# Slice attention logits two tiles ahead of the sums, and the second layer's relation weights loaded among the gathers

## The chip, the cores and the metric

The program runs on one core of a Trainium2 chip. The time is in microseconds (us) of device time, from one launch to its end; the median of three runs of the kernel before is 1000.19 us. A core has a matrix engine (TensorE, PE in the profile), a vector engine (VectorE, DVE), an activation engine (ScalarE, ACT), GpSimd (POOL), and SyncE (SP), which here only waits and issues transfers. Each works through its own queue in order; semaphores tie them together. Sixteen DMA engines carry the transfers of all queues.

## The reference, cut to what matters

Eight residual steps on x of 625 nodes by 256 features, each on the layer norm of x: a relational graph layer, a gated mixture of 8 experts, a Chebyshev graph layer, slice attention, a weighted graph layer, a mixture of 16 experts, a graph layer with edge features, and a binary tree of 255 nodes. Two of them matter here.

```python
# step 1: relational graph layer, twice, 8 relations, 10000 edges
xW = einsum('ni,rio->rno', x, W)            # relation table, 8 x 625 rows
msg = xW[edge_type, src]                    # one row for each edge
agg = segment_sum(msg, dst, num_segments=625)
h = agg + x @ self_w + b                    # layer one: relu(h); layer two: out
...
# step 4: slice attention, 8 heads of 64, 64 slices each
slice_weights = softmax((x_mid @ W_slice + b_slice) / temp, axis=-1)
slice_norm = slice_weights.sum(axis=2)
slice_token = einsum('bhnc,bhng->bhgc', fx_mid, slice_weights)
slice_token = slice_token / (slice_norm[..., None] + 1e-05)
# attention of the 64 slices of a head among themselves -> out_slice
out_x = einsum('bhgc,bhng->bhnc', out_slice, slice_weights)
```

## The kernel before, in words

The 625 nodes lie in 5 tiles of 125 rows (`NT`, `P`), the 10000 edges in 80 chunks of 125 (`CH`), sorted by destination. The order on each engine is the order in which its block of code is written; nothing is scheduled automatically.

*Relational layers.* For each tile TensorE turns the features (`table_rows`) and multiplies them by pairs of relation weights (`table_pairs`). ScalarE copies each pair out of PSUM (L748) and stores it to the relation table in HBM (L751, two transfers for a pair, 120 and 5 partitions). Layer one uses the weights `RW1`, layer two `RW2`, which is a view of `later_w`. When all rows are stored (L651), GpSimd gathers one chunk of 125 rows after the other from the table into `MSG` (L662). Eight semaphores (`LANES`) take the landings in turn, and a gather waits for the one eight before it. SyncE waits for the landings in order (L479) and counts them on in `msg_landed` (L480). In the same loop it issues a load of later weights after every second chunk (L482). Meanwhile TensorE counts edges (`counts`, L1045 and L1048), and then sums the messages tile by tile (`sums`, L1055) from one-hot matrices that VectorE writes (L1786 to L1792). The counts come in the order tile 1, 2, 3, 4, 0, the last together with the sums of tile 0. Before the counts TensorE and ScalarE load the chunk range of each tile into registers. Between the sums of layer one TensorE computes the table of layer two, for which it waits on `rel2_in`, all four loads of `RW2`.

The loads of `RW2` are four transfers of 512 KB. SyncE issues them at L454, when TensorE has turned and multiplied the last tile of layer one's table (`rows_turn(1, 0)` on `turn_mm`), ahead of the loop over landings.

*Slice attention.* For each tile t:
- TensorE computes the logits of 512 slices (`slice_logits`, four matmuls of 128x512 in the trace, L999, since `rowprod` is a helper) into bank 6 + t mod 2. It waits for `slice_biased`, the sign that VectorE has read the bank of tile t - 2.
- VectorE adds the bias (L2076), takes the maximum (L2078) and subtracts it (L2080); ScalarE takes the exponential (L872); VectorE sums (L2085), inverts (L2087) and multiplies (L2089, `slice_weighted`).
- TensorE, in `slice_sums`, waits for `slice_weighted`, turns the weights (L1369), which ScalarE copies out (L876), and adds the weighted sums to four banks (L1372).

VectorE's order is logits 0, logits 1, then weights t and logits t + 2 in turn. ScalarE's is exponentials 0, 1, then exponential t + 2 and copy t. After the last tile VectorE starts on the sums at L2105.

Of the kernel before, what the change touches and what calls it, by code (L numbers as in the profile page):

```python
# [24 lines left out]
R = 8  # L25
# [44 lines left out]
def build(nc, a, out, stop=99):  # L70
    v, pe, act, pool, sp = nc.vector, nc.tensor, nc.scalar, nc.gpsimd, nc.sync
# [7 lines left out]
    with ExitStack() as ctx:  # L79
# [5 lines left out]
        def sem(name):  # L85
            if name not in sems:
                sems[name] = ctx.enter_context(nc.semaphore(name))
            return sems[name]
# [48 lines left out]
        RW2 = later_w[:].rearrange("p (r k d) -> p r k d", r=R, k=KD)  # L137
# [221 lines left out]
        def rows_turn(layer, t):  # L359

            return R // 2 * NT * layer + NT * layer + (5 * t if layer else max(0, 5 * t - 4))
# [35 lines left out]
        def yslot(t, base):  # L397

            return PS[0:P, base + t // 2, (t % 2) * D:(t % 2) * D + D]
# [21 lines left out]
        def _(_sp):  # L421
# [6 lines left out]
            def relations(w, q):  # L428
                return w.rearrange("r (p k) n -> p r k n", k=KD)[:, 2 * q:2 * q + 2]
# [17 lines left out]
            if stop > 0:  # L447
                ev = a["edge_attr_64"].rearrange("(c p) f -> p c f", p=P)
                sp.wait_ge(sem("turn_mm"), rows_turn(0, 2))
                for p0, p1 in ((0, SPLIT), (SPLIT, P)):  # L450
                    sp.dma_start(EA[p0:p1, 0:CH, :], ev[p0:p1]).then_inc(sem("attr_in"), 16)
                sp.wait_ge(sem("turn_mm"), rows_turn(1, 0))
                for q in range(R // 2):
                    sp.dma_start(RW2[:, 2 * q:2 * q + 2], relations(a["L0_gnn_W2"], q)).then_inc(sem("rel2_in"), 16)  # L454

            later = [
                (wg0[:], feat(a["L0_ffn_Wg"])), (wg2[:], feat(a["L2_ffn_gate_w"])),
# [14 lines left out]
            if stop > 0:  # L472

                sp.wait_ge(sem("bd_zeroed"), 1)
                for layer in range(2):
                    weights = (later, reused)[layer]
                    for c in range(CH):
                        n = layer * CH + c
                        sp.wait_ge(sem(f"gathered{n % LANES}"), 16 * (n // LANES + 1))  # L479
                        sp.sem_inc(sem("msg_landed"), 1)  # L480
                        if c % 2 and c // 2 < len(weights):
                            sp.dma_start(*weights[c // 2]).then_inc(sem("weights_in"), 16)  # L482
                    sp.sem_inc(sem("msg_landed"), CHP - CH)
# [481 lines left out]
        def _(_t):  # L965
            edges = EdgePasses()

            def rows(j=0):
                return slice(j * P, j * P + P)
# [26 lines left out]
            def rowprod(dst, w, t, n=None, start=True, stop_=True):  # L996

                for k in range(KD):
                    last = pe.matmul(dst, XT[:, k, rows(t)], w[:, k, :] if n is None else w[:, k, n],  # L999
                                     start=start and k == 0, stop=stop_ and k == KD - 1, skip_group_check=True)  # L1000
                return last
# [352 lines left out]
            if stop > 3:  # L1354
                features(4, XAk)

                def slice_logits(t):

                    if t >= 2:
                        pe.wait_ge(sem("slice_biased"), t - 1)  # L1360
                    rowprod(PS[0:P, 6 + t % 2, :], slice_w, t).then_inc(sem("logit_mm"), 1)

                def slice_sums(t):

                    pe.wait_ge(sem("slice_weighted"), t + 1)
                    if t >= 2:
                        pe.wait_ge(sem("swt"), t - 1)
                    for m in range(HP):
                        last = pe.transpose(PS[:, 4 + t % 2, rows(m)], SW[:, t, m * 128:m * 128 + 128], ident[0:P, 0:P])  # L1369
                    last.then_inc(sem("swt_mm"), 1)  # L1370
                    for m in range(HP):
                        last = pe.matmul(PS[:, m, 0:D + 1], SW[:, t, m * 128:m * 128 + 128], XA[:, t, :],  # L1372
                                         start=(t == 0), stop=(t == NT - 1), skip_group_check=True)
                    return last
# [1 line left out]
                slice_logits(0)  # L1376
                slice_logits(1)
                for t in range(NT):
                    last = slice_sums(t)
                    if t + 2 < NT:  # L1380
                        slice_logits(t + 2)
                last.then_inc(sem("attn_mm"), 1)

                pe.wait_ge(sem("swt"), NT)
# [2 lines left out]
                for m in range(HP):  # L1387
# [6 lines left out]
                    last = pe.transpose(PS[0:1, 6, m * 128:m * 128 + 128], UN[:, m, D:D + 1], ident[:])  # L1394
# [3 lines left out]
                for m in range(HP):  # L1398
                    c = slice(m * 128, m * 128 + 128)
                    for k in range(KD):  # L1400
                        pe.matmul(PS[:, 7, c], wfx[:, k, c], UNT[:, k, c], start=(k == 0), stop=False, skip_group_check=True)
                    last = pe.matmul(PS[:, 7, c], bfx[0:1, c], mass[:, c], start=False, stop=True, skip_group_check=True)
# [3 lines left out]
                for m in range(HP):  # L1406
                    last = pe.matmul(PS[:, m // 2, (m % 2) * 128:(m % 2) * 128 + 128], QK, STT[:, m, :], start=True, stop=True, skip_group_check=True)
# [9 lines left out]
                for m in range(HP):  # L1417
                    last = pe.matmul(PS[:, 4, m * 128:m * 128 + 128], KST[:, m, :], STT[:, m, :], start=True, stop=True, skip_group_check=True)
# [4 lines left out]
                for m in range(HP):  # L1423
                    last = pe.transpose(PS[:, 5 + m // 2, (m % 2) * 128:(m % 2) * 128 + 128], ABD[:, m, :], ident[:])
# [7 lines left out]
                for t in range(NT):  # L1432
                    for m in range(HP):
                        last = pe.matmul(PS[0:P, 3 + t, 0:D], SWT[:, m, rows(t)], ZS[:, m, :], start=(m == 0), stop=(m == HP - 1))
                    last.then_inc(sem("attn_out_mm"), 1)
            if stop > 4:
                features(5)
                for t in range(NT):
                    last = rowprod(yslot(t, 3), w2T, t)
# [6 lines left out]
            if stop > 6:  # L1446
                features(7)
                for t in range(NT):
                    last = rowprod(yslot(t, 3), l3w, t)
# [6 lines left out]
            if stop > 7:  # L1456
# [4 lines left out]
                for k in range(KD):  # L1461
                    pe.transpose(PS[:, 3, k * 256:k * 256 + 128], w1rk[:, 0, k, :], ident[:])
                    last = pe.transpose(PS[:, 3, k * 256 + 128:k * 256 + 255], w1rk[0:127, 1, k, :], ident[0:127, 0:127])
# [3 lines left out]
                for t in range(NT):  # L1467
                    last = rowprod(yslot(t, 4)[:, 0:NODES], w1T, t, n=slice(0, NODES))
# [3 lines left out]
                for t in range(NT):  # L1472
# [5 lines left out]
                    last = pe.matmul(place, upper_b[0:P, 0:P], LB[:, t, :], start=False, stop=True, skip_group_check=True)  # L1478
# [3 lines left out]
                for o in range(2):  # L1482
                    for t in range(NT):
                        last = pe.matmul(PS[:, 7, o:o + 1], TM[:, t, o * 128:o * 128 + 128], ones[:, 0:1],
                                         start=(t == 0), stop=(t == NT - 1), skip_group_check=True)
# [3 lines left out]
                for k in range(KD):  # L1489
                    for bank, c0, c1 in bank_pair(3 + 2 * k):  # L1490
                        for t in range(NT):
                            last = pe.matmul(PS[:, bank, 0:c1 - c0], XNk[:, t, k, :], PERM[:, t, c0:c1],  # L1492
                                             start=(t == 0), stop=(t == NT - 1), skip_group_check=True)
# [9 lines left out]
                for o in range(2):  # L1503
                    for t in range(NT):
                        last = pe.transpose(PS[0:128 - o, 2 * o + t // 4, rows(t % 4)], CXI[:, t, o * 128:o * 128 + 128 - o], ident[0:P, 0:P])
# [3 lines left out]
                for t in range(NT):  # L1509
                    for o in range(2):  # L1510
                        last = pe.matmul(yslot(t, 0), COT[0:128 - o, o, rows(t)], b2s[0:128 - o, o, :], start=(o == 0), stop=(o == 1))
# [7 lines left out]
                for o in range(2):  # L1519
                    last = pe.matmul(PS[:, 7, 20:20 + NT], ones_b[:], present_b[:, o, :], start=(o == 0), stop=(o == 1), skip_group_check=True)  # L1520
                last.then_inc(sem("tree_products"), 1)

                for bank, c0, c1 in bank_pair(3 + 2 * 0):
                    for t in range(NT):
                        last = pe.matmul(PS[0:128, bank, 0:c1 - c0], CXI[:, t, 0:128], PERM[:, t, c0:c1],
                                         start=(t == 0), stop=(t == NT - 1), skip_group_check=True)
# [3 lines left out]
                for t in range(NT):  # L1530
                    bank = (7, 0, 1)[t // 2]
                    for o in range(2):
                        last = pe.matmul(PS[0:1, bank, (t % 2) * STEPS:(t % 2) * STEPS + STEPS], nodecol[:, o:o + 1], SO[:, t, o, :],
                                         start=(o == 0), stop=(o == 1), skip_group_check=True)
                last.then_inc(sem("tree_products"), 1)

                for bank, c0, c1 in bank_pair(3 + 2 * 1):
                    for t in range(NT):
                        last = pe.matmul(PS[0:127, bank, 0:c1 - c0], CXI[:, t, 128:NODES], PERM[:, t, c0:c1],
                                         start=(t == 0), stop=(t == NT - 1), skip_group_check=True)  # L1540
# [4 lines left out]
                for t in range(NT):  # L1545
                    for o in range(2):
                        last = pe.matmul(PS[0:P, t, 0:STEPS], COS[0:128 - o, o, rows(t)], SO[0:128 - o, t, o, :], start=(o == 0), stop=(o == 1))
# [760 lines left out]
```

## Time and profile before

| | us |
|---|---|
| median of three runs | 1000.19 |
| lowest and highest of them | 993.45, 1001.88 |
| the profiled execution | 990.62 |
| its span, first to last instruction | 988.8 |
| TensorE (PE) busy | 823.8 (83%) |
| VectorE (DVE) busy | 464.3 (47%) |
| GpSimd (POOL) busy | 291.2 (29%) |
| ScalarE (ACT) busy | 242.0 (24%) |

The span is that of one profiled execution; 1.8 us lie around it. An engine's share is an average over all stages. The chain of waits is followed back from the last instruction: at each step to what released it, or to the instruction ahead of it on its engine. A granted clock of 1.00 is TensorE's full 2.4 GHz, 0.5 is 1.2 GHz.

### The profile page before, as it was taken

Reading aid. Unit: us, or ns where it says so; the run is one execution under the profiler, and the core shown is the slowest. Engines: PE = TensorE matmul, PEld = TensorE weight load, DVE = VectorE, ACT = ScalarE, POOL = GpSimd, SP = SyncE. Lnnn points to the kernel's source line nnn. Section 1 sums busy time; section 2 is a strip of 40 time slices with the busy share of each in tenths; the row PEclk is TensorE's granted clock in tenths of the full one; section 3 lists DMA queues with packets and bytes.
Section 4 is the critical chain, followed back from the end, with each engine's and each line's share of the span. In section 5 each row is a group of like instructions: output and inputs, shape, how many; then the busy total and the mean of one; then the engine's idle time right before and its main releaser. Section 6 shows DMA issues by size and latency. Waiting matters only on the chain.

```text
span 988.8 us, 17628 instructions
## 1 busy us (share of the span) xinstructions
PE 823.8 (83%) x4264; PEld 683.4 (69%) x4264; DVE 464.3 (47%) x1435; ACT 242.0 (24%) x697; POOL 291.2 (29%) x293
## 2 busy tenths in 40 slices
PE   4849999989999977988976787389838598999994
PEld 3748887767799666977854566289726475888884
DVE  5118763246554654235573346522264423455552
ACT  2314321238977023320020221023210211000000
POOL 3038788418788604530000000235500003010000
PEclk9969999999999979998997888599968789899998
DMA  6955435536333306960000001499610002899993
GB/s 192 216 175 132 117 90 128 149 79 170 86 85 83 81 22 225 355 190 1 1 1 0 1 1 27 130 314 335 231 52 1 0 1 62 291 307 317 311 303 103
DMA packets 102144, 132.58 MB, mean 134 GB/s; under 512 B 34049, under 2 KB 67790, under 8 KB 102098
## 3 DMA queue, kind: packets, MB, share of 16 engines
q1 hardware_dynamic: 54143, 69.13, 22.6%
q0 software_dynamic: 25536, 32.09, 12.8%
q10 hardware_dynamic: 22418, 30.82, 9.9%
q8 instruction: 19, 0.31, 0.1%
q14 instruction: 28, 0.22, 0.1%
HBM read 114.96 MB, written 16.87 MB: 133 GB/s over the span
## 4 chain that ended last, share of the span: by engine, by line
PE 59%; DVE 10%; POOL 8%; DMA 8%; issue 6%; DVEq 3%; ACT 3%; SPq 1%; ACTq 0%; POOLq 0%; PEldq 0%
PE PS L999 25%; POOL arena L662 8%; PE PS L1045 6%; PE PS L1055 5%; PE PS L1285 4%; PE PS L1244 4%; PE PS L1233 4%; DMA relation_table<-arena 2%; DMA arena<-in_L_ffn_w 2%; DMA arena<-moe_token_rows,arena 1%; PE PS L1372 1%; DVE bst L1588 1%; PE PS L1492 1%; DVE XN L1580 1%; ACT arena L763 1%
## 5 line engine op out<-in xcount | busy, mean ns | idle before, releaser
L662 POOL DMA_INDIRECT arena<-relation_table,GI x160 | 195.9, 1224 | 136.1 <-issue 136.1
L999 PE MATMUL PS<-arena,XT 128*125 128x256 f32 (+1 forms) x788 | 184.3, 396 | 9.4 <-DMA arena<-in_L_ffn_w2s 3.9
L999 PEld LDWEIGHTS PS<-arena,XT 128*125 128x125 f32 x788 | 152.0, 194 | 39.4 <-issue 15.6
L1045 PE MATMUL PS<-arena 125*125 125x313 bf16 x720 | 127.4, 305 | 8.6 <-ACT arena L763 6.3
L593 POOL DMA_INDIRECT arena<-moe_token_rows,arena x41 | 40.8, 994 | 262.8 <-issue 197.9
L1786 DVE TENSOR_SCALAR arena<-io,EF 125x625 bf16<-125x625 f16 x180 | 78.8, 438 | 73.5 <-PE PS L1055 31.4
L1045 PEld LDWEIGHTS PS<-arena 125*125 125x125 bf16 x720 | 90.2, 138 | 29.9 <-ACT arena L763 12.5
L2273 DVE SCALAR_TENSOR_TENSOR arena<-PS,arena 125x256 f32<-125x256 f32 x152 | 73.7, 485 | 67.2 <-PE PS L999 61.0
L1055 PE MATMUL PS<-arena 125*125 x360 | 99.8, 393 | 3.3 <-DVE arena L1792 2.7
L763 ACT ACTIVATE arena<-arena,WP 125x125 bf16<-125x125 f32 x270 | 84.7, 390 | 16.5 <-DVE arena L1788 15.1
L1055 PEld LDWEIGHTS PS<-arena 125*125 125x125 f32 x360 | 59.0, 187 | 19.0 <-issue 14.4
L999 PE MATMUL PS<-later_w,XT 128*125 128x256 f32 (+1 forms) x260 | 62.7, 402 | 5.0 <-ACT XT L737 4.0
L1233 PE MATMUL PS<-arena 128*128 128x128 f32 x496 | 63.0, 284 | 3.1 <-DMA arena<-in_L_ffn_w 2.2
L1233 PEld LDWEIGHTS PS<-arena 128*128 128x128 f32 x496 | 61.4, 200 | 5.6 <-ACT arena L824 2.8
L999 PEld LDWEIGHTS PS<-later_w,XT 128*125 128x125 f32 x260 | 51.5, 200 | 14.5 <-issue 4.8
L1244 PE MATMUL PS<-arena 128*128 128x256 f32 x248 | 59.2, 382 | 2.4 <-ACT arena L824 2.1
L1285 PE MATMUL PS<-arena,graph 125*125 125x256 f32 x250 | 56.0, 381 | 3.9 <-DVE arena L2173 2.1
L1792 DVE TENSOR_SCALAR arena<-io,EF 125x125 f32<-125x125 f16 x102 | 31.3, 323 | 55.9 <-PE PS L1055 50.8
L701 ACT ACTIVATE std<-mv,eps 125x1 f32<-125x1 f32 x45 | 13.1, 294 | 180.8 <-DVE mv L1590 180.8
L824 ACT ACTIVATE arena<-PS,b1T 128x128 f32<-128x128 f32 x124 | 35.1, 369 | 87.6 <-PE PS L1233 87.5
L1285 PEld LDWEIGHTS PS<-arena,graph 125*125 125x125 f32 x250 | 46.5, 188 | 12.7 <-DVE arena L2173 2.5
L1244 PEld LDWEIGHTS PS<-arena 128*128 128x128 f32 x248 | 44.9, 191 | 8.1 <-ACT arena L824 2.4
(446 smaller groups left out, 936.2 us busy)
## 6 DMA issues: line engine op xcount, KB each, us to landing
arena<-in_L_ffn_w2s SPq DMA_DIRECT2D x76, 256.0 KB, 4.2
arena<-in_L_ffn_w2s ACTq DMA_DIRECT2D x76, 256.0 KB, 4.0
arena<-in_L_ffn_w SPq DMA_DIRECT2D x36, 512.0 KB, 6.4
arena<-in_L_ffn_W SPq DMA_DIRECT2D x26, 512.0 KB, 6.5
relation_table<-arena ACTq DMA_DIRECT2D x40, 240.0 KB
arena<-relation_table,GI POOLq DMA_INDIRECT x160, 4.2
graph<-in_edge_attr SPq DMA_DIRECT2D x1, 2400.0 KB
arena<-moe_expert_rows SPq DMA_DIRECT2D x10, 240.0 KB
```

Source lines behind the costliest of these rows:

```text
L593: pool.indirect_dma_start(out=XB[:, b, :], out_offset=None, in_=token_rows[tag], in_offset=bass.IndirectOffsetOnAxis(ap=rows, axis=0)).the ...
L662: pool.indirect_dma_start(out=MSG[:, c, :], out_offset=None, in_=tables[layer], in_offset=bass.IndirectOffsetOnAxis(ap=GI[:, c:c + 1], axi ...
L763: last = act.activation(OHB[:, b, i, 0:P], OHF[:, b, :], ACT.Copy, scale=WP3[:, i, bass.ds(c + b, 1)])
L824: act.activation(HT[:, b, m, :], hidden_slot(b, m), func, bias=b1T[:, bass.ds(e * MH + (b1off + m), 1)]).then_inc(sem("hidden"), 1)
L999: last = pe.matmul(dst, XT[:, k, rows(t)], w[:, k, :] if n is None else w[:, k, n], start=start and k == 0, stop=stop_ and k == KD - 1, sk ...
L1045: last = pe.matmul(PS[0:P, bank, 0:c1 - c0], OHB[:, b, i, 0:P], OHS[:, b, c0:c1], start=False, stop=False, skip_group_check=True)
L1055: return pe.matmul(acc, OHF[:, b, :], MSG[:, bass.ds(c, 1), :], start=False, stop=False, skip_group_check=True)
L1233: last = pe.matmul(hidden_slot(b, m), W1[:, b, k, m * 128:m * 128 + 128], XBT[:, b, k, :], start=(k == 0), stop=(k == KD - 1), skip_group_ ...
L1244: last = pe.matmul(PS[:, 5 + b, 0:D], HT[:, b, m, :], W2[:, b, m, :], start=(m == 0), stop=(m == MH - 1))
L1285: last = pe.matmul(dst, mat[:, j, rows(i)], rhs(j), start=(j == 0), stop=stop_ and j == NT - 1, skip_group_check=True)
L1786: v.tensor_scalar(OHS[:, b, 0:N], io16[:], EF[:, 0, col], None, ALU.is_equal)
L2273: v.scalar_tensor_tensor(out=own, in0=PS[0:P, u, 0:D], scalar=CL[:, t, bass.ds(i * TU + u, 1)], in1=own, op0=ALU.mult, op1=ALU.add).then_i ...
```

## The change

In SyncE's block the four loads of `RW2` and the wait ahead of them are taken out. Each load is now issued in the loop over the landings of layer one, behind the landings of chunks 0, 2, 4 and 6. In TensorE's block the logits of tile t + 2 are written ahead of the sums of tile t. Nothing else differs.

```diff
@@ -449,9 +449,6 @@
                 sp.wait_ge(sem("turn_mm"), rows_turn(0, 2))
                 for p0, p1 in ((0, SPLIT), (SPLIT, P)):
                     sp.dma_start(EA[p0:p1, 0:CH, :], ev[p0:p1]).then_inc(sem("attr_in"), 16)
-                sp.wait_ge(sem("turn_mm"), rows_turn(1, 0))
-                for q in range(R // 2):
-                    sp.dma_start(RW2[:, 2 * q:2 * q + 2], relations(a["L0_gnn_W2"], q)).then_inc(sem("rel2_in"), 16)
 
             later = [
@@ -478,6 +475,9 @@
                         n = layer * CH + c
                         sp.wait_ge(sem(f"gathered{n % LANES}"), 16 * (n // LANES + 1))
                         sp.sem_inc(sem("msg_landed"), 1)
+                        if layer == 0 and c % 2 == 0 and c // 2 < R // 2:
+                            q = c // 2
+                            sp.dma_start(RW2[:, 2 * q:2 * q + 2], relations(a["L0_gnn_W2"], q)).then_inc(sem("rel2_in"), 16)
                         if c % 2 and c // 2 < len(weights):
                             sp.dma_start(*weights[c // 2]).then_inc(sem("weights_in"), 16)
                     sp.sem_inc(sem("msg_landed"), CHP - CH)
@@ -1376,9 +1376,9 @@
                 slice_logits(0)
                 slice_logits(1)
                 for t in range(NT):
-                    last = slice_sums(t)
                     if t + 2 < NT:
                         slice_logits(t + 2)
+                    last = slice_sums(t)
                 last.then_inc(sem("attn_mm"), 1)
```

TensorE in slice attention before, as written: L999 are the logits of a tile (two rows each here, one for each half of the features), L1369 the turned weights, L1372 the sums.

```order
L999 MATMUL PS<-arena,XT 125x512 x4
L1369 MATMUL PS<-ident,arena 128x125 x4
L1372 MATMUL PS<-arena 128x257 x4
L999 MATMUL PS<-arena,XT 125x512 x2
L1369 MATMUL PS<-ident,arena 128x125 x4
L1372 MATMUL PS<-arena 128x257 x4
L999 MATMUL PS<-arena,XT 125x512 x2
L1369 MATMUL PS<-ident,arena 128x125 x4
L1372 MATMUL PS<-arena 128x257 x4
L999 MATMUL PS<-arena,XT 125x512 x2
```

The same engine and place in the change.

```order
L999 MATMUL PS<-arena,XT 125x512 x6
L1369 MATMUL PS<-ident,arena 128x125 x4
L1372 MATMUL PS<-arena 128x257 x4
L999 MATMUL PS<-arena,XT 125x512 x2
L1369 MATMUL PS<-ident,arena 128x125 x4
L1372 MATMUL PS<-arena 128x257 x4
L999 MATMUL PS<-arena,XT 125x512 x2
L1369 MATMUL PS<-ident,arena 128x125 x4
L1372 MATMUL PS<-arena 128x257 x4
L1369 MATMUL PS<-ident,arena 128x125 x4
```

Three tiles' logits instead of two stand ahead of the first sums, and the last two tiles' sums follow each other.

SyncE's transfers from the edge attributes to the first later weights, the difference (`later_w` is `RW2`; L480 and L482 are in the loop over landings).

```order
 L451 DMA graph<-in_edge_attr 120x80x64
 L451 DMA graph<-in_edge_attr 5x80x64
-L454 DMA later_w<-in_L_gnn_W 128x2x512 x4
+L480 DMA later_w<-in_L_gnn_W 128x2x512
 L482 DMA wg<-in_L_ffn_Wg 128x16
+L480 DMA later_w<-in_L_gnn_W 128x2x512
 L482 DMA wg<-in_L_ffn_gate_w 128x32
+L480 DMA later_w<-in_L_gnn_W 128x2x512
 L482 DMA wout<-in_L_ffn_W_out 128x4x256
+L480 DMA later_w<-in_L_gnn_W 128x2x512
 L482 DMA l3w<-in_L_gnn_weight 128x512
```

The four loads leave the place behind the edge attributes and alternate with the first four later weights, each behind a gather's landing.

## Rows read from the trace of the kernel before

**Rows 1.** The page's first line.

```profile
span 988.8 us, 17628 instructions
```

**Rows 2.** Chain of waits, slice attention: start us, length us, what.

```profile
509.97 3.59 PE PS L999 x4
...
519.66 0.74 PE PS L1369 x4
520.40 3.32 PE PS L1372 x8
523.73 1.73 PE PS L999 x4
525.48 0.69 DVE arena L2076
...
529.41 0.65 PE PS L1369 x4
530.06 3.06 PE PS L1372 x8
533.12 2.10 PE PS L999 x4
...
548.93 1.09 PE PS L1369 x4
550.02 3.43 PE PS L1372 x8
553.46 0.83 PE PS L1369 x4
554.29 1.77 PE PS L1372 x8
556.08 0.16 DVE arena L2105
```

**Rows 3.** Waits of VectorE and TensorE, 509.9 to 556.2: us, times, longest.

```profile
DVE arena L2076 <- PE PS L999: 20.6, 4, 5.9
...
PE PS L1369 <- DVE arena L2089: 16.3, 4, 4.4
```

**Rows 4.** Timeline, VectorE, the last tile's weights.

```profile
549.82 0.69 DVE L2089 TENSOR_TENSOR arena<-arena 125x512 f32<-125x512 f32 x1
```

**Rows 5.** Busy time by stretch: PE, PEld, DVE, ACT, POOL, granted clock, DMA.

```profile
520.00:523.50 3.50, 3.50 (x11) 2.85 (x10) 0.00 (x0) 0.00 (x0) 0.00 (x0) 0.51 0.00 0
523.50:530.30 6.80, 2.83 (x11) 1.46 (x11) 3.56 (x6) 1.09 (x2) 0.00 (x0) 1.00 0.00 0
```

**Rows 6.** Chain of waits, last table stores and first gather.

```profile
57.61 6.30 DMA relation_table<-arena
...
65.08 1.39 POOL arena L662
```

**Rows 7.** Timeline, edge layers: table stores, first gathers, TensorE.

```profile
57.26 0.72 ACTq L751 DMA_DIRECT2D relation_table<-arena  x2
...
70.19 0.83 PE L1037 MATMUL PS<-zeros 125*125 125x313 bf16 x3 [12.46 <-issue]
...
151.95 7.14 PE L999 MATMUL PS<-later_w,XT 128*125 128x256 f32 x32 [0.55 <-ACT XT L737]
...
215.03 0.71 ACTq L751 DMA_DIRECT2D relation_table<-arena  x2
...
218.64 1.21 POOL L662 DMA_INDIRECT arena<-relation_table,GI  x1 [31.63 <-issue]
```

**Rows 8.** Waits of TensorE, 150 to 356 us.

```profile
PE PS L1055 <- SPq L480: 0.2, 1, 0.2
```

**Rows 9.** Chain of waits, the last gather that it lists in layer one.

```profile
163.08 4.17 DMA arena<-relation_table,GI
```

**Rows 10.** Transfers by issue: engine, count, size, median us to landing.

```profile
later_w<-in_L_gnn_W SPq DMA_DIRECT2D x4, 512.0 KB, 6.9
```

**Rows 11.** Busy time by stretch, columns as in rows 5.

```profile
61.00:65.00 4.00, 0.00 (x0) 0.00 (x0) 0.00 (x0) 0.00 (x0) 0.00 (x0) 0.50 1.03 390
```

## The prediction

> **What bounds the kernel now.** I read the totals first, then the chain of waits, and then, for the two places that the change touches, the waits, the timeline and the busy time by stretch. Look in the totals for the span only: 988.8 us [rows 1]. Shares of busy time over a program of some fifteen stages say little about two of them.
>
> *Slice attention.* Here the chain of waits hands over from engine to engine: TensorE turns and sums tile 0 (0.74 and 3.32 us), multiplies the logits of tile 2 (1.73), VectorE starts on them at 525.48, and TensorE goes on with tile 1 at 529.41 [rows 2]. From 519.66 to 529.41 is 9.75 us, and the same pattern comes three times (to 548.93). What is to be seen is that nothing overlaps: VectorE waits for TensorE before the logits of a tile, 20.6 us in four waits, and TensorE waits for VectorE before a tile's sums, 16.3 us in four waits [rows 3]. Two engines in turn, neither busy, so a reordering can pay its full length.
>
> *Edge layer one.* Before the gathers the chain follows the last stores of the relation table: 6.30 us of landing from 57.61, and the first gather at 65.08 [rows 6]. From there it lists one gather after another up to the one at 163.08, whose landing (4.17 us) releases TensorE [rows 9]. That reads as if 98 us were gather-bound. The wait list corrects it: from 150 us to the end of both edge layers TensorE waited for gathers once, for 0.2 us [rows 8]. The chain merely followed the last release; TensorE's own work arrived at that place only 0.2 us earlier.
>
> **Edit 1: the logits of tile t+2 go ahead of the sums of tile t.** No instruction is added or removed. TensorE's order becomes L0 L1 L2 S0 L3 S1 L4 S2 S3 S4 (L logits, S transposes and sums); VectorE's and ScalarE's stay: logits of 0 and 1, weights of 0, then logits of 2, weights of 1, and so on. I walk through it from the moment that is the same in both, TensorE's start on S0 at 519.66, when the weights of tile 0 are ready [rows 2].
> - L2 needs only the logits bank of tile 0 freed by the bias addition, which is over before the 519.66 mark by several us, so it runs in TensorE's idle time ahead of S0 and costs nothing; should that cover be gone it costs 1.73 us, as in [rows 2].
> - VectorE, which now finds L2 ready, does logits of 2 and weights of 1 at once. That pair takes 529.41 − 525.48 = 3.9 us [rows 2], so the weights of 1 are ready at 523.5.
> - TensorE: S0 to 523.73, as now. L3 takes the place that L2 had: 523.73 to 525.48. S1 follows without a wait, at the last tile's price of 0.83 + 1.77 = 2.6 us [rows 2]: to 528.1. L4: to 529.8.
> - VectorE: logits of 3 and weights of 2 from 525.48 to 529.4; logits of 4 and weights of 3 from 529.8 to 533.7; weights of 4, without logits ahead, take 550.51 − 548.88 = 1.6 us (end of the row in [rows 4]; 548.88 is just ahead of TensorE's 548.93 in [rows 2]): to 535.3.
> - TensorE: S2 529.8 to 532.4; S3 waits for the weights of 3, 533.7 to 536.4; S4 to 539.0.
>
> VectorE now starts on the sums at 556.08 [rows 2], then at 539.0: **17.0 us less**. What is late next is mixed: TensorE's stream (S0 L3 S1 L4) until 529.8, then VectorE for one tile, then TensorE. The added waits: L3 and L4 stand ahead of S1 and S2 and wait for the bias addition of tiles 1 and 2, which VectorE has done before 520.4; queued behind them are the sums, for which nobody waits but the end. ScalarE's copy of a tile's turned weights stands in its queue behind an exponential, and S2 to S4 need only the copy of two tiles before, for which ScalarE has a whole tile's time. I cost these at nothing.
>
> The choice in this sum is TensorE's price. Eight matmuls of sums take 3.32 us where the granted clock is 0.51 (nearly the lower level, 1.2 GHz) and 1.77 us at the end; the stretch behind the first ran at 1.00, 2.4 GHz [rows 2, 5]. At present the engine sits idle for some 4 us ahead of each tile's sums, and part of the sums run at the lower level. With the durations of the middle tiles (0.65 + 3.06 = 3.7 for sums, 2.10 for logits [rows 2]) the same walk gives L3 525.8, S1 529.5, L4 531.6, S2 535.3, S3 535.5 to 539.2, S4 543.0: 13.1 us less. I take 17.0, because from 519.66 to 532.4 TensorE would have no idle time, and the first 1.00 stretch came right behind one busy stretch; 13.1 stays as an end of the range.
> The Trainium skill ("TensorE: Matmul & The Clock Gate", on HAM oscillation) says that gaps in TensorE's work bring the lower clock back and that restructuring for continuous work keeps the higher. By that rule the sum is the 17.0; by the trace's present mix of clocks it is the 13.1.
>
> **Edit 2: four loads of 512 KB leave the place behind the last table row and go behind the landings of gathers 0, 2, 4 and 6.** They are the same four loads; on SP's queue each is now ahead of the count of the next landed gather. One issue holds SP for under 1 us, gathers come every 1.5 us, and TensorE first reads a gathered message after four tiles of counts: nothing. The product that reads these weights starts at 151.95 [rows 7]; a load lands in 6.9 us [rows 10], so they are there some 70 us early.
> - What is gained: at present the last table store is issued at 57.26 and 57.6 and the first gather comes at 65.08, 7.1 us after the pair's issue ends (57.98). In layer two, with no loads about, the pair issued from 215.03 to 215.74 is followed by the first gather at 218.64, 2.9 us after [rows 7]. So the gathers should start 4.2 us earlier, near 60.9.
> - What of it is on the path: TensorE begins its counts at 70.19 after 12.46 us that the trace calls issue [rows 7]: register loads of the tile ranges, no transfer in them, so that start stays. From there it waits for no gather until the end of tile 2, which it reaches 0.2 us before the landing at 167.25 (163.08 + 4.17, [rows 9]). Only its wait of 0.2 us goes [rows 8]. **0.2 us less.**
> - Bounds: 4.2 less, if TensorE's pace follows the gathers in a way the wait list hides; and on the other end the loads' own transfer time. With them alone the engines move 390 GB/s [rows 11], so 2.1 MB are 5.4 us; if the gathers lost all of that, gather 64 would land 1.2 us later than now and TensorE 1.2 us later with it. I take 0.2, by the wait row, which is at the very place.
>
> The Trainium skill ("DMA: Bandwidth & Descriptors", rules for kernel authors) says that transfers issued from different engines run on the same 16 DMA engines and interleave, which speaks against this edit. By that rule edit 2 would cost the 1.2 us rather than give 0.2.
>
> **Sum.** 17.0 + 0.2 = 17.2 us. The profiled execution took 990.62 us (span 988.8), so it would take 973.4. It lies 9.6 us under the median of the three timed runs, 1000.19 (993.45 to 1001.88); against the median the forecast is 983.0.
>
> **Rivals.**
> - *The gathers did pace TensorE.* For it: the chain walks through 65 gathers. Against: one wait of 0.2 us. Edit 2 then gives 4.2: 1000.19 − 21.2 = 979.0. Chance 0.06.
> - *TensorE stays at the lower clock through the stage.* For it: two of the middle tiles' sums ran so. Sums 1.09 + 3.43 = 4.5 and logits 3.59 [rows 2] give L3 527.3, S1 531.8, L4 535.4, S2 539.9, S3 544.5, S4 549.0: 7.1 us less, 7.3 in all, 992.9. Against: the stream is continuous. Chance 0.08.
> - *The order alone does not free the engines*, or what is won comes back later as a wait in the attention on slices. For it: one semaphore that I misjudge would restore the lock step. Against: every condition of L2, L3 and L4 is met before its turn in the walk above; behind the stage no transfer is awaited. 0 to 5 us less, about 998. Chance 0.09.
> - *The loads starve the gathers* (ends slower). The place is gather 64, for which TensorE has no slack left. If each load held the gathers for its 6.9 us of landing, gather 64 would be 4 × 6.9 − 4.2 = 23.4 us late; with 17.0 won later that is 6.4 us slower, 1006.6. It decides from (17.0 + 4.2) / 4 = 5.3 us of hold-up for each load. Against: eight gathers may be in flight, 1.5 us apart, and other loads of the same size already run among them. Chance 0.03.
>
> **How the numbers follow.** The forecast has 0.74, own range 993.45 − 17.2 = 976 to 1001.88 − 13.1 = 989. The range takes in the first two rivals: 972 (993.45 − 21.2) to 993. A difference of about 1%, 10 us, is what a measurement of this kernel tells from none. The forecast clears it with its 17 us in nearly all its cases, the first rival too; the second and third do not; the last is over neither by much. Faster 0.83, same 0.14, slower 0.03.
>
> **What would show it.** Right: VectorE's wait for logits falls from 20.6 to some 2.5 us, TensorE's wait for weights from 16.3 to about 4, and the stage from its first logits at 509.97 to VectorE's start on the sums shrinks from 46.1 to 29 us; sums of about 2.6 us from the second tile on. The first gather comes 3 us behind the last store's issue, and TensorE waits for none, with its counts starting where they did. Wrong: tiles still 9.75 us apart; sums still over 3 us each; TensorE waiting for gathers; the edge layer ending over 1 us from where it did.

## The result, and the profile after

| | before | changed |
|---|---|---|
| median of the timed runs, us | 999.31 | 983.13 |
| their lowest and highest | 993.45, 1001.88 | 979.37, 984.02 |
| span of the profiled execution | 988.8 | 977.6 |

The ratio is 0.9851, with a 95% interval of 0.9818 to 0.9883: 1.5% faster, 16.2 us between the medians, where 17.2 were forecast. Timed again beside others on another occasion, the changed kernel gave 979.37 against 997.81 (0.9829, 0.9789 to 0.987). The two profiled spans differ by 11.2 us only; the trace of before is one of its faster executions.

The chain of waits in slice attention, changed kernel (start us, length us, what); the rows that answer to [rows 2]:

```profile
510.67 3.35 PE PS L999 x4
...
514.04 0.69 DVE arena L2076
...
520.11 0.97 PE PS L1369 x4
521.09 3.09 PE PS L1372 x8
524.17 1.73 PE PS L999 x4
...
525.93 0.69 DVE arena L2076
...
529.81 0.69 DVE arena L2076
...
533.74 0.65 PE PS L1369 x4
534.39 1.74 PE PS L1372 x8
536.12 0.43 PE PS L1369 x4
536.55 1.75 PE PS L1372 x8
...
538.33 0.16 DVE arena L2105
```

The lock step is gone. VectorE's bias additions (L2076) of tiles 3 and 4 stand 3.9 us apart, where those of before stood 9.76 apart, and the last tiles' sums run at 1.74 us for eight matmuls. From VectorE's first bias addition to its start on the sums are 24.3 us now; before they were 42.5 (513.58 to 556.08). The stage is 18.2 us shorter.

The waits of the two engines, changed kernel, 505 to 545 us (total, times, longest), for [rows 3]:

```profile
DVE arena L2076 <- PE PS L999: 4.8, 2, 2.7
...
PE PS L1369 <- DVE arena L2089: 4.2, 2, 2.7
```

VectorE's wait fell from 20.6 to 4.8 us, TensorE's from 16.3 to 4.2. VectorE's two numbers both hold the wait in front of the first logits (2.9 us before, 2.7 now), so between tiles it fell from 17.7 to 2.1.

What follows the stage became longer. The chain of before first, then that of the changed kernel, both in the attention among the slices:

```profile
563.32 0.64 PE PS L1401 x4
...
564.93 1.13 PE PS L1407 x8
```

```profile
543.45 0.64 PE PS L1401 x4
...
544.70 1.15 PE PS L1401 x4
...
549.00 2.05 PE PS L1407 x8
```

The same eight matmuls take 2.05 instead of 1.13 us. Busy time by stretch, with the columns of [rows 5] (the granted clock is the last but two), before and then changed:

```profile
557.60:571.30 13.70, 9.96 (x64) 7.83 (x61) 5.13 (x10) 4.53 (x10) 0.00 (x0) 1.00 0.00 1
```

```profile
544.20:554.40 10.20, 9.65 (x35) 8.13 (x35) 0.84 (x2) 1.33 (x3) 0.00 (x0) 0.50 0.01 2
```

Before, 13.7 us of this attention in one piece ran at 2.4 GHz; now 10.2 us of it run at 1.2 GHz. From VectorE's start on the sums to the first output product (L1434) it takes 24.1 us (538.33 to 562.41) where it took 19.7 (556.08 to 575.81): **4.4 of the 18.2 us are given back.**

The edge layer, timeline of the changed kernel, for [rows 7]:

```profile
56.86 0.71 ACTq L751 DMA_DIRECT2D relation_table<-arena  x2
...
60.63 1.40 POOL L662 DMA_INDIRECT arena<-relation_table,GI  x1 [51.99 <-issue]
...
69.72 0.83 PE L1037 MATMUL PS<-zeros 125*125 125x313 bf16 x3 [12.40 <-issue]
```

The gathers start 3.1 us behind the last store's issue (57.57) instead of 7.1, and at 60.63 instead of 65.08. TensorE's first work for the counts, the clearing of their banks (L1037), starts at 69.72 instead of 70.19. VectorE's first work behind layer one comes 1.6 us earlier (204.37 instead of 205.96), and TensorE's wait of 0.2 us for gathers there [rows 8] is gone. One wait of 0.9 us stands in layer two instead (the product at 330.26); the line, 150 to 356 us:

```profile
PE PS L1055 <- SPq L477: 0.9, 1, 0.9
```

### The profile page after: what moved, and what is told of

It is laid out like the page before. It is cut to its first block, busy times and chain, and to the rows that moved or that the text cites. A ratio compares the mean times of both kernels' runs of the same rounds, so it can differ in the third digit from the quotient of the medians.

```text
span 977.6 us, 17628 instructions
## 1 busy us (share of the span) xinstructions
PE 826.4 (85%) x4264; PEld 684.4 (70%) x4264; DVE 463.8 (47%) x1435; ACT 242.6 (25%) x697; POOL 291.8 (30%) x293
## 3 DMA queue, kind: packets, MB, share of 16 engines
q10 hardware_dynamic: 22418, 30.82, 10.2%
## 4 chain that ended last, share of the span: by engine, by line
PE 59%; DVE 10%; POOL 9%; DMA 8%; issue 7%; DVEq 3%; ACT 2%; SPq 1%; ACTq 0%; POOLq 0%; PEldq 0%
PE PS L999 24%; POOL arena L662 9%; PE PS L1055 6%; PE PS L1244 5%; PE PS L1233 5%; PE PS L1285 5%; PE PS L1045 2%; DMA relation_table<-arena 2%; DMA arena<-moe_token_rows,arena 1%; PE PS L1492 1%; DVE bst L1588 1%; PE PS L1048 1%; DVE XN L1580 1%; DMA arena<-in_L_ffn_w2s 1%; DMA arena<-in_L_ffn_W 1%
## 5 line engine op out<-in xcount | busy, mean ns | idle before, releaser
L999 PE MATMUL PS<-arena,XT 128*125 128x256 f32 (+1 forms) x788 | 181.7, 392 | 10.1 <-DMA arena<-in_L_ffn_w2s 5.1
L999 PEld LDWEIGHTS PS<-arena,XT 128*125 128x125 f32 x788 | 149.8, 191 | 39.4 <-issue 15.5
L1045 PE MATMUL PS<-arena 125*125 125x313 bf16 x720 | 127.9, 307 | 8.9 <-ACT arena L763 5.8
L1045 PEld LDWEIGHTS PS<-arena 125*125 125x125 bf16 x720 | 91.2, 139 | 30.2 <-ACT arena L763 12.3
L763 ACT ACTIVATE arena<-arena,WP 125x125 bf16<-125x125 f32 x270 | 84.9, 391 | 17.6 <-DVE arena L1788 16.3
L999 PE MATMUL PS<-later_w,XT 128*125 128x256 f32 (+1 forms) x260 | 62.1, 399 | 5.0 <-ACT XT L737 4.0
L999 PEld LDWEIGHTS PS<-later_w,XT 128*125 128x125 f32 x260 | 51.0, 198 | 14.5 <-issue 4.8
L701 ACT ACTIVATE std<-mv,eps 125x1 f32<-125x1 f32 x45 | 13.1, 294 | 180.4 <-DVE mv L1590 180.4
```

The costliest lines, as they stand in the source:

```text
L763: last = act.activation(OHB[:, b, i, 0:P], OHF[:, b, :], ACT.Copy, scale=WP3[:, i, bass.ds(c + b, 1)])
L1045: last = pe.matmul(PS[0:P, bank, 0:c1 - c0], OHB[:, b, i, 0:P], OHS[:, b, c0:c1], start=False, stop=False, skip_group_check=True)
```

## The experiments

Fillers in the table are matmuls whose result nobody uses; they are explained with e5. The kernel before ran beside each group: 996.59 us for e1 to e4, 997.81 for e5 to e8, 996.92 for e9 and e10, 997.28 for e11 and e12.

| | median, us | ratio to before | 95% interval |
|---|---|---|---|
| e1 new order of logits only | 980.23 | 0.9831 | 0.9810 to 0.9853 |
| e2 moved loads only | 995.02 | 0.9982 | 0.9960 to 1.0005 |
| e3 changed, registers early | 985.53 | 0.9865 | 0.9836 to 0.9894 |
| e4 before, registers early | 1003.03 | 1.0056 | 1.0036 to 1.0077 |
| e5 changed, fillers | 973.09 | 0.9767 | 0.9723 to 0.9812 |
| e6 as e1, fillers | 973.51 | 0.9787 | 0.9745 to 0.9828 |
| e7 changed, again | 979.37 | 0.9829 | 0.9789 to 0.9870 |
| e8 as e1, again | 979.51 | 0.9831 | 0.9784 to 0.9877 |
| e9 before, fillers in the stage | 990.93 | 0.9939 | 0.9920 to 0.9958 |
| e10 before, fillers behind it | 996.19 | 0.9976 | 0.9949 to 1.0003 |
| e11 changed, one register a pair | 989.28 | 0.9902 | 0.9873 to 0.9930 |
| e12 before, one register a pair | 1006.47 | 1.0088 | 1.0062 to 1.0115 |

**Which of the two edits.** e1 has the hunk of slice attention only, e2 the two hunks of SyncE only.

> Only the logits of tile t+2 go ahead of the sums of tile t; the relation weights load where the kernel before loads them. Theory: nearly the whole gain is this edit. VectorE starts on the sums some 17.5 us earlier counted from TensorE's first logits (28 us instead of 46), and 3 to 4 us are given back between there and the attention output because TensorE's lower clock now falls on the matmuls at 542 to 554. So 14 to 17 us under the kernel before. Rival, that the moved loads carry a good part: 8 to 11 us only.

> Only the relation weights' loads move into the loop over landings; slice attention as in the kernel before. Theory: the first gather starts 4 us earlier (near 61), and TensorE ends its first edge layer 0 to 1.5 us earlier, since its counts start after the register loads at 70 and are not paced by gathers: time within 2 us of the kernel before. Rival, gathers pace TensorE: 4 us faster. Rival, the loads slow the gathers: 1 us or more slower.

e1 is 16.4 us under before: the order of the logits is all of the gain that can be measured, and "8 to 11 us only" falls. Its stage took 24.3 us (517.08 to 541.38) like the changed kernel's, and its attention the same lower clock:

```profile
541.38 0.16 DVE arena L2105
...
551.94 2.04 PE PS L1407 x8
```

e2 is 1.6 us under before, with an interval from 4.0 us faster to 0.5 slower, so it cannot be told from nothing. Its first gather did start early, at 62.09, 3.1 us behind the end of the last table store's issue (58.98):

```profile
58.27 0.71 ACTq L751 DMA_DIRECT2D relation_table<-arena  x2
62.09 1.39 POOL L662 DMA_INDIRECT arena<-relation_table,GI  x1 [53.46 <-issue]
```

e7 and e8 are the changed kernel and e1 side by side on one chip.

> The changed kernel once more, to stand beside the others of this call on the same chip. Theory: 983 with the time within 2 us of the kernel that has the new order of logits alone, 980. Rival, that the moved loads cost something: 3 us or more above it.

> The kernel with the new order of logits alone, on the same chip as the changed kernel. Theory, the moved loads are worth nothing either way: within 2 us of it. Rival, they cost: 3 us or more below it. Rival, they gain: 2 us or more above it.

979.37 and 979.51: no worth of the moved loads can be measured, in either direction. The six times of e7 spread over 5.8 us and those of e8 over 9.5, so an effect of one or two us would not be seen in them. The traces show a small one. Between 150 and 356 us TensorE waits for gathers in each of the six kernels whose edge layers are those of before (0.2 us before, 1.3 in e1, 0.5 in e6, 0.6 in e8, 1.3 in e9, 0.6 in e10); e1's line:

```profile
PE PS L1055 <- SPq L480: 1.3, 2, 0.7
```

With the loads moved there is no such wait in e2, e5 and e7, and the one of 0.9 us in the changed kernel's own trace.

**Why an earlier gather brings nothing.** My reason was TensorE's own start at 70 us, behind 17 register loads. e3 and e4 take these forward, into the products of the table.

```diff
 # TensorE, table_pairs, layer 0, tiles 2 to 4: behind each pair of products
                     last.then_inc(sem("turn_mm"), 1)
+                    if layer == 0 and t >= 2:
+                        i = (t - 2) * (R // 2) + q
...
+                        for _ in range(2 if i < 5 else 1):
+                            load_next()
...
 # ScalarE: the two lengths and tile 1 behind tile 1, tiles 2 and 3 behind tile 2
```

> The changed kernel, and TensorE's 17 register loads of the chunk ranges are spread behind its products of tiles 2 to 4 of the relation table, 11 of ScalarE's 17 behind tiles 1 and 2. Counts then start near 61 to 62 instead of 69.7. Theory: with TensorE's late start taken away the gathers set the pace of its first sums, and their earlier start now counts: the first edge layer ends 3 to 5 us earlier than in the changed kernel, so 979 us. Rival, the early gathers are worth nothing for another reason (VectorE's one-hots bind): no change from 983.

> The kernel before with the same early register loads. Theory: the gathers start at 65 as before and are what TensorE then waits for, so the end of its sums of tile 2 stays near 167 and the time falls by under 1 us, although counts start 8 us earlier. Rival, TensorE's own start was the limit: 4 us or more faster.

The edit failed in what it was to do. The first count itself (L1045 before, L1050 here) came at 71.16 us in e4, where it comes at 70.83 before, and the products of the table ended at 65 instead of 56. The waits of e4 from 24 to 66 us and its products of the table say why:

```profile
PE PS L1004 <- ACT XT L737: 5.5, 2, 3.0
```

```profile
50.88 0.37 ACT L737 COPY XT<-PS 128x250 f32<-128x250 f32 x1 [4.63 <-issue]
...
51.40 14.01 PE L1004 MATMUL PS<-arena,XT 128*125 128x256 f32 x56 [3.03 <-ACT XT L737]
```

ScalarE's block of loads stood ahead of its copy of the next tile's turned features, and the products of that tile waited for the copy. TensorE's own loads, one or two behind each pair, did no harm: ScalarE's copies of the last five pairs come 1.73 us apart (58.61 to 65.52), as before (49.74 to 56.64). And TensorE, which cleared the banks 2.5 us earlier than before (67.73) and was ready for the first count at 68, waited once more for ScalarE, which had six loads left in front of its part (2.95 us, L765).

e11 and e12 spread ScalarE's loads too, one behind each pair of products on both engines, the other five behind the table.

```diff
 # TensorE and ScalarE, layer 0, tiles 2 to 4: behind each pair of products (ScalarE: behind the pair's two stores)
+                    if layer == 0 and t >= 2:
...
+                        load_next()
 # both, behind the table
-                edges.steps, edges.layer_steps = pass_lengths(pe)
...
+                while len(loaded) < 17:
+                    load_next()
```

> The changed kernel with one register load behind each pair of products of tiles 2 to 4 of the table, on TensorE and on ScalarE, and the other 5 behind the table. e3 put blocks of 5 and 6 on ScalarE, for which TensorE then waited; one at a time should fit into the 1.1 us that ScalarE waits for each pair. The table ends where it did (56 to 57), counts start near 62 instead of 69.7. Theory: the gathers, from 60.6, become the limit at chunk 64, which lands near 163; the first edge layer ends about 3 us earlier than in the changed kernel (its first work behind the layer at 201 instead of 204.4), 976 to 977 against 979.4. Rival, VectorE's one-hots or the table limit it: no gain.

> The kernel before with the same register loads, one behind each pair. Theory: counts start near 62, but the gathers start at 65 as before and chunk 64 lands at 167 as before, so TensorE now waits for gathers (several us in the wait list) and the first edge layer ends where it did, at 205 to 206; the time falls by under 1 us. Rival, TensorE's start was the limit by itself: the layer ends 4 us or more earlier, and the time falls by as much.

These missed as well. ScalarE's copies of pairs of the last tiles in e12, and then before:

```profile
54.65 0.59 ACT L761 COPY arena<-PS 125x512 f32<-125x512 f32 x1 [2.06 <-issue]
55.27 0.84 ACTq L764 DMA_DIRECT2D relation_table<-arena  x2
57.29 0.59 ACT L761 COPY arena<-PS 125x512 f32<-125x512 f32 x1 [2.06 <-issue]
```

```profile
53.19 0.58 ACT L748 COPY arena<-PS 125x512 f32<-125x512 f32 x1 [1.14 <-PE PS L999]
53.80 0.71 ACTq L751 DMA_DIRECT2D relation_table<-arena  x2
54.92 0.58 ACT L748 COPY arena<-PS 125x512 f32<-125x512 f32 x1 [1.14 <-PE PS L999]
```

The copies are 2.64 us apart instead of 1.73, and ScalarE no longer waits for TensorE between them. Two issues now take 0.84 us, and from their end (56.11) to the next copy there are 1.2 us in which the engine has the one load, its register operations and its semaphores. The table again ended 9 us late, the issue of the last table stores ended at 69.5 (e11) and 69.8 us instead of 58.0, and the first counts came at 73.80 (e11) and 74.06 (e12). So in none of the four did the counts start earlier. That TensorE's own start is the limit of the layer was **not shown by an experiment**; it is argued from the wait list and from e7 and e8 being equal.

The four are of use in another way. The late stores moved the gathers back by more than the counts, and so made kernels in which the gathers do hold TensorE up. Its waits in e4 and e3, 100 to 215 us:

```profile
PE PS L1060 <- SPq L480: 4.3, 7, 0.9
```

```profile
PE PS L1060 <- SPq L477: 3.6, 6, 1.0
```

The first gathers of e3 and of e4, and VectorE's first work behind the sums of layer one in e3 and in e4:

```profile
69.71 1.39 POOL L662 DMA_INDIRECT arena<-relation_table,GI  x1 [60.96 <-issue]
```

```profile
75.02 1.39 POOL L662 DMA_INDIRECT arena<-relation_table,GI  x1 [66.27 <-issue]
```

```profile
213.11 3.40 DVE L1752 TENSOR_REDUCE sc<-graph 125x5 f32<-125x3125 f32 x1
```

```profile
216.43 3.40 DVE L1752 TENSOR_REDUCE sc<-graph 125x5 f32<-125x3125 f32 x1
```

With the loads moved the gathers start 5.3 us earlier and the layer ends 3.3 us earlier; between e11 and e12 it is 4.6 us (73.04 and 77.64) and 0.8 us (218.26 and 219.08). In e2 and in the kernel before the same row stands at 205.6 and 206.0. Even with the gathers in the way, then, only a part of their earlier start reaches the end of the layer. In the whole time it cannot be read: e3 and e4 are 17.5 us apart, e11 and e12 17.2, which is what the new order of logits gives by itself (16.4 in e1, 18.3 in e8).

**What is given back.** The fillers are matmuls into a bank that nobody reads at the time, in places where TensorE waits.

```diff
+                def keep_busy(n):
+                    for _ in range(n):
+                        pe.matmul(PS[0:P, 7, 0:HALF[0]], ones_b[0:P, 0:P], zeros[0:P, 0:HALF[0]], start=True, stop=True, skip_group_check=True)
 # 8 ahead of slice_sums(3), 8 behind slice_sums(4), 8 behind the turned sums (attn_mm 2),
 # 8 ahead of the wait for attn_a 7, 4 ahead of that for attn_v 9
```

> The changed kernel with 36 matmuls of 125x313 bf16 whose result is overwritten (8 ahead of the sums of tile 3, 8 behind the sums of tile 4, 8 behind the turned sums, 8 and 4 ahead of two later waits of the attention on slices), about 1 us each eight, where TensorE now waits. Theory, the 4.4 us given back are the lower clock at 544 to 554: the granted clock there goes to 1.00, four matmuls of L1401 take 0.64 us again instead of 1.15, from VectorE's start on the sums to its end of the attention some 4 to 6 us come back, and the time falls from 983 to 978 or 979. Rival, the matmuls are slow for another reason, or the fillers cost what they bring: 983 to 986.

> The same fillers in the kernel with the new order of logits alone, the relation weights loading where they did before. Theory: the fillers act on the attention only, so it gains the same 4 to 6 us over the 980 that this kernel had without them, 975 to 976. Rival: no gain, 980 or more.

The gain came, and somewhat larger than expected: e5 is 6.3 us under e7, e6 is 6.0 under e8, all four on one chip. The clock of e5 did not come back whole. The chain and the busy time by stretch of e5 (L1411 and L1417 are L1401 and L1407 of the changed kernel):

```profile
547.48 0.64 PE PS L1411 x4
...
549.08 1.64 PE PS L1417 x8
```

```profile
544.20:554.40 10.20, 9.58 (x49) 8.09 (x50) 2.47 (x5) 1.69 (x4) 0.00 (x0) 0.83 0.00 0
554.40:571.00 16.60, 14.06 (x72) 11.64 (x71) 9.99 (x32) 5.49 (x12) 0.00 (x0) 1.00 0.01 2
```

The clock of the stretch rose from 0.50 to 0.83, and so it did at the same distance from VectorE's start on the sums (546.10 to 556.30). From that start to the first output product the kernel takes 19.9 us (540.24 to 560.17) instead of 24.1. In e6 the same stretch (545.20 to 555.40) ran at 1.00, and it takes 18.3. So 4.2 of e5's 6.3 us and 5.8 of e6's 6.0 lie in this attention. Added matmuls without a use shortened the program, and the rows show no other cause than the clock. e5 is also the fastest kernel of this study, 2.3% under before.

**How much of the stage's gain is order, how much clock.** e9 keeps the old order and puts 24 such matmuls in front of the wait of each of the sums of tiles 0 to 3, into the bank that the turned weights take next. e10 keeps the old order and has only the fillers behind the stage.

> The kernel before with 24 matmuls of 125x313 bf16, whose result is overwritten, in each wait of TensorE ahead of the sums of tiles 0 to 3: some 3.2 us in waits of 4 us. It separates the clock from the order. Theory: the lock step stays, 7 us of a tile's 9.75 are not matmuls at the lower clock, so only the lower clock's share falls: the sums go from 3.7 to 2.5 us, the logits from 2.1 to 1.75, a tile from 9.75 to about 8.3, and VectorE's start on the sums comes 5 to 6 us earlier from TensorE's first logits (37 us instead of 42.5 from VectorE's first bias addition), of the 18 that the new order brings. Rival: the order itself is worth little and the clock is most of the gain, 12 us or more.

> The kernel before with the fillers of the attention on slices alone (8, 8, 8 and 4 matmuls behind the last tile's sums, as in the changed kernel with fillers). Theory: here the attention mostly ran at the higher clock already, so they bring only the one stretch at 571 to 575, 1 to 2 us at most (997 to 995), against the 6 us that they brought in the changed kernel: the 4.4 us are a loss that the change itself causes. Rival: the fillers help whatever stands ahead of them, 5 us or more.

The chain of waits of e9, one tile:

```profile
524.91 0.65 PE PS L1371 x4
525.55 1.74 PE PS L1374 x8
527.29 1.73 PE PS L999 x4
529.05 0.69 DVE arena L2078
...
532.98 0.65 PE PS L1371 x4
...
553.71 0.16 DVE arena L2107
```

A tile takes 8.07 us, and the stage 34.9 (518.83 to 553.71) against 42.5 before and 24.3 in the changed kernel: as these traces split it, 7.6 us for the clock, 2 more than I expected, and the other 10.6 for the overlap. The forecast for the stage was 5 to 6 us of clock. The three tiles in lock step gave 5.1 of it (9.76 to 8.07 each); what I missed is the last two tiles' sums. Before, those of tile 3 were all at the lower clock (1.09 and 3.43 us [rows 2]) and now take 2.39; those of tile 4 went from 2.60 to 2.18. The time fell by 6.0 us, not by 7.6, and its attention too fell to the lower clock:

```profile
559.40:569.60 10.20, 9.65 (x35) 8.13 (x35) 0.84 (x2) 1.32 (x3) 0.00 (x0) 0.50 0.00 0
```

Is the loss behind the stage tied to the new order? From VectorE's start on the sums to the first output product it takes 24.1 us in each kernel with the new order and without fillers (changed, e1, e3, e7, e8, e11). With the old order it takes 19.7 before and in e2, 18.3 in e4 and 19.9 in e10, but 22.7 in e9, whose stage ran at the full clock, and 22.7 in e12, which has no filler at all and keeps the old order in the stage. So it came with the new order every time, and is not exclusive to it: measured against e12 the new order gives back 1.4 us, not 4.4. What the clock follows there stays open. e10 brought 0.7 us, where 1 to 2 were forecast, and 0.7 cannot be told from nothing. It does not show that fillers are of no use in the old order: the attention of e10 ran in part at the lower clock even with them (eight matmuls of L1414, L1407 before, took 2.04 us), and e12, whose stage took 43.5 us as that of e10 did and which has no fillers, needed 2.8 us more there.

## Why the prediction was right, and where it was not

- *Edit 1, 17.0 us.* The mechanism and the order of events came as walked through. Measured is 18.2. The difference is the price of the sums, put at 2.6 us each: those of tiles 3 and 4 took 2.39 and 2.18 and end the chain, and those of tile 1 took 2.2, so the logits of tile 4 were ready just when VectorE came to them (529.81, with no wait), where the walk had VectorE 0.4 us waiting. The forecast of VectorE's wait (20.6 to 2.5) left out the wait in front of the first logits; without it 2.1 were measured. The choice of the higher clock over the mix of the middle tiles (13.1) was right: after the first sums (0.50 of the clock in 3.4 us, as before) all of the stage ran at 1.00. In e6, e7 and e8 the first sums too ran at the higher clock (1.74 us), and the stage took 23.3 to 23.4 instead of 24.3. The Trainium skill's rule ("TensorE: Matmul & The Clock Gate", on HAM oscillation), that gaps bring the lower clock and continuous work avoids it, agrees with e9, e5 and the stage itself. It does not account for the stretch behind the stage: there the clock was 1.00 for 5.9 us in which TensorE was busy for 3.5, and then 0.50 for 10.2 us in which it was busy for 9.65.
- *The work behind the stage, costed at nothing.* This is the step that failed. It gave back 4.4 us, for which I had only a rival in which nearly the whole gain goes (0 to 5 us left), and for another reason (a wait restored). Nothing waited longer there; the same matmuls ran at the lower clock. By the traces edit 1 brings 18.2 − 4.4 = 13.8 us up to the end of the attention.
- *Edit 2, 0.2 us.* Right in its argument: gathers 4.4 us earlier (4.2 forecast), none of it reaching the end. In the changed kernel's trace the first work behind layer one was 1.6 us ahead, more than the 1 us that the prediction had named as a sign of being wrong; by the end of layer two nothing was left of it (the last clearing of banks at 351.75 and 351.76), and TensorE had waited for a gather once, for 0.9 us, where no wait was forecast. In e2 the first work behind layer one was only 0.3 us ahead. The chain of waits had named 65 gathers as critical, the wait list a mere 0.2 us; the wait list was right. The row of waits is also where the Trainium skill's rule on shared DMA engines ("DMA: Bandwidth & Descriptors", rules for kernel authors) could have shown against the edit: the loads among the gathers landed in 5.8 us in the median, against 6.9 at their old place, and e7 and e8 differ by 0.1 us, so the 1.2 us of that reading did not come.
- *The sum.* 983.0 was forecast and 983.13 measured. That is closer than the steps deserve, and so in part luck: the sum of the steps as the first two traces show them is 13.8 and at most 1, while the medians differ by 16 to 18 us (16.2, 16.4, 18.4). The traces of the other kernels show how far one execution can mislead. From VectorE's first bias addition to the first output product the old order takes 62.2 us before and in e2, 62.6 in e4 and 66.2 in e12; the new order without fillers takes 47.4 to 48.4. So the new order is worth 13.8 to 18.7 us up to there, by the pair of traces that is taken. How the 2 to 4 us that are left divide between this scatter and the rest of the program stays open.
- *Rivals.* "The gathers did pace TensorE" (4.2 us for edit 2) fell by e2, whose interval ends at 4.0, and by the waits of at most 1.3 us, "lower clock through the stage" by the clock rows, "the loads starve the gathers" by the gathers' start and e2. "The order alone does not free the engines" fell for the stage; of its second half, that what is won comes back later, a part came, with a cause that it did not name.

## What to carry to other kernels

Where two engines take turns on a chain of tiles, look for a step of a later tile whose input is ready; issued ahead of the waiting one it cost nothing here, and two waits of 4 to 6 us in each tile went. Before a transfer is moved to make an early stage earlier, read the wait list of the engine that consumes it: a chain of waits follows the last release even when it was last by 0.2 us. And once waits are gone, look at the granted clock of the stretches behind them as well; the same work can come back slower, and a few matmuls without a use in the remaining waits brought 6 us here.

## What was not expected of the hardware

In these kernels a register load was cheap on one engine and not on the other. One behind a pair of products on TensorE was hidden (pairs stayed 1.73 us apart). On ScalarE, right behind two store issues, it made pairs 2.64 us apart and the issues 0.84 instead of 0.72 us. That the load alone does it is inferred, since no run has it on ScalarE without the one on TensorE. Either way of taking the 17 loads forward ended the table 9 us later (e3, e4, e11, e12), and the kernels became slower: e4 by 6.4 and e12 by 9.2 us than the kernel before beside them, e3 by 5.3 than e1 beside it, and e11 is 8.0 us under before, where the changed kernel is 16 to 18. The lower clock came not in the stage that had the long waits, once these were gone, but some 6 us behind its end, in work whose own waits are about 1.2 us each; four or eight matmuls of 125x313 in the waits raised the clock of that stretch from 0.50 to 0.83.
